# The end of two state-space tiles in one pass on 128 partitions, and the last maxima of an image placed before its last keys

**Profile.** One profiled execution on the slowest core, in us unless ns is written; L12 is line 12 of the kernel. 1 busy time (PEld: TensorE's weight loads), 2 busy tenths in 40 slices (PEclk: granted clock), 3 DMA queues, 4 the chain that ended last, 5 costly groups with the idle time before them and its releaser, 6 DMA issues.

```text
span 11115.4 us, 157096 instructions
## 1 busy us (share of the span) xinstructions
PE 10334.1 (93%) x35559; PEld 3868.1 (35%) x35559; DVE 9431.7 (85%) x12277; ACT 7792.9 (70%) x12782; POOL 8055.7 (72%) x4698
## 2 busy tenths in 40 slices
PE   5999999999999899999999999999999999999998
PEld 2333333333333333333333333333333333333333
DVE  5555555555555699999999999999999999999999
ACT  2434444344443588888888888888888888888888
POOL 6143141340400499999999999999999999999999
PEclk9999999999999999999999999999999999999999
DMA  2011010010100244454455445445544554454445
GB/s 65 11 26 33 4 33 18 20 33 11 26 3 3 107 194 187 194 198 190 187 198 198 187 191 198 194 186 195 198 190 188 198 197 187 191 198 194 186 195 199
DMA packets 406958, 1503.47 MB, mean 135 GB/s; under 512 B 178322, under 2 KB 178450, under 8 KB 266392
## 3 DMA queue, kind: packets, MB, share of 16 engines
q1 hardware_dynamic: 406680, 1500.00, 35.9%
HBM read 1447.68 MB, written 52.15 MB: 135 GB/s over the span
## 4 chain that ended last, share of the span: by engine, by line
PE 40%; issue 12%; DVE 8%; POOL 6%; DVEq 1%; POOLq 0%; ACT 0%; DMA 0%; SPq 0%; ACTq 0%
PE ybank L1454 20%; PE bbank L1444 5%; DVE h L1220 3%; POOL e L1092 3%; POOL ed L1087 3%; PE ubank L1406 2%; PE pbank L1428 2%; DVE bbank L1199 2%; PE vbank L1402 2%; PE vbank L1410 2%; PE ubank L1412 2%; PE vbank L1403 2%; PE ybank L1452 2%; DVE qn L1189 2%; DVE dl L1178 1%
## 5 line engine op out<-in xcount | busy, mean ns | idle before, releaser
L1129 POOL TENSOR_TENSOR pr<-h,cc 128x1024 f32<-128x1024 f32 x2054 | 4843.2, 2358 | 300.4 <-DVE h L1220 151.7
L1454 PE MATMUL ybank<-pr,m_small 128*128 128x512 f32 x8212 | 3889.3, 595 | 326.0 <-POOL pr L1129 326.0
L1220 DVE TENSOR_TENSOR_SCAN h<-da,h,bbank 128x512 f32<-128x512 f32 x3339 | 4147.6, 1260 | 0.0
L368 DVE TENSOR_REDUCE mpart<-s 128x1 f32<-128x512 f32 x2048 | 1345.6, 686 | 1366.3 <-PE s L688 1360.1
L1344 ACT ACTIVATE da<-dl,a 128x512 f32<-128x512 f32 x3342 | 2284.8, 713 | 239.3 <-DVE dl L1178 229.4
L638 ACT ACTIVATE prob<-st 128x512 f32<-128x512 f32 x2048 | 1102.6, 594 | 1887.5 <-PE st L820 1853.9
L1199 DVE TENSOR_TENSOR bbank<-bbank,du 128x512 f32<-128x512 f32 x3340 | 2240.1, 671 | 7.5 <-PE bbank L1444 4.5
L1454 PEld LDWEIGHTS ybank<-pr,m_small 128*128 128x128 f32 x8212 | 1538.2, 190 | 1671.1 <-issue 1049.7
L297 POOL TENSOR_TENSOR qm<-qf,qh 128x512 bf16<-128x512 f32 x56 | 65.0, 1160 | 2041.5 <-ACT qh L613 2041.3
L1444 PE MATMUL bbank<-bcs,selb 96*128 96x512 bf16 x3341 | 1200.2, 384 | 224.2 <-DVE h L1220 223.5
L711 PE MATMUL ob<-prob,vv 128*64 128x512 f32 x4096 | 1039.4, 610 | 0.0
(11 more groups left out here) (164 smaller groups left out, 12492.4 us busy)
## 6 DMA issues: line engine op xcount, KB each, us to landing
cc<-c_rows SPq DMA_DIRECT2D x1032, 1024.0 KB, 8.2
cc<-c_rows SPq DMA_DIRECT2D x258, 768.0 KB, 12.2
upw<-up SPq DMA_DIRECT2D x260, 256.0 KB, 10.9
xin<-x SPq DMA_DIRECT2D x128, 512.0 KB, 6.6
out<-ot SPq DMA_DIRECT2D x256, 128.0 KB, 2.5
zw<-zn_tokens SPq DMA_DIRECT2D x780, 32.0 KB, 11.1
c_rows<-crows SPq DMA_DIRECT2D x258, 38.0 KB
zn_tokens<-znb SPq DMA_DIRECT2D x64, 128.0 KB, 2.0
```

Source lines behind the costliest of these rows:

```text
L368: dve.tensor_reduce(mpart[:, qb * 8 + kc:qb * 8 + kc + 1], s1[t % 2][:, :], AX.X, ALU.max).then_inc(s1_max, 1)
L1129: pool.tensor_tensor(pr[:, pair, :], h[:, n - 1:n + 1, :], cc[par][:, n - 1:n + 1, :], ALU.mult)\
L1220: dve.tensor_tensor_scan(h[:, n, :], decay, inp, h[:, n, TB - 1:TB], ALU.mult, ALU.add).then_inc(scan_done, 1)
L1454: pe.matmul(ybank[:, :], w("ident"), pr[:, n % 8, :], start=False, stop=(n == S - 1))\
```

**Old kernel.**

- time, median of 3: 11116.04 us (11115.11 to 11117.47)
- profiled execution: its time, its span: 11117.08 us, 11115.4 us
- granted TensorE clock, mean: 0.994
- TensorE (PE) busy: 10334.1 us, 93%
- VectorE (DVE) busy: 9431.7 us, 85%
- ScalarE (ACT) busy: 7792.9 us, 70%
- GpSimd (POOL) busy: 8055.7 us, 72%
- state space, 4000 to 7500 us: PE, DVE, ACT, POOL busy: 3240.75, 3488.33, 2988.63, 3346.53 us

**Reference program.**

```python
conv = conv_b                          # 4 taps over xh
for k in range(D_CONV):
    conv = conv + xp[k:k + L] * conv_w[:, k]
xc = jax.nn.silu(conv)
dbc = xc @ x_proj_w.T                  # dt (4), B (16), C (16)
delta = jax.nn.softplus(dt @ dt_proj_w.T + dt_proj_b)
def step(h, t):                        # 128 channels x 16 states
    d, b, c, xt = t
    h = h * jnp.exp(d[:, None] * A) + (d * xt)[:, None] * b[None, :]
    return (h, h @ c)
...
y = (ys + xc * D) * jax.nn.silu(z)
p = (y @ out_proj_w.T) @ proj_w.T + proj_b          # 64 channels
mu, var = mean(p), mean(square(p - mu))
out = silu((p - mu) * rsqrt(var + LN_EPS) * ln_g + ln_b) + x
```

**Modification.** In the state space the end of a tile (projection, square, variance, root, quotient, SiLU, residual) is done once for two tiles, one on partitions 0 to 63 and one on 64 to 127. The gate `yb` has two buffers; the projection of both stands at step 5 of every second tile; the variance goes from `pbank` to `ubank` at step 10; logarithm and root go to step 13, the quotient to step 15 of the tile after. On VectorE `dl` goes from step 11 to 10, on GpSimd `du` from 12 to 10. In the attention ScalarE's and VectorE's negated maxima of the next chunk go ahead of the last sigmoid and keys of the next image, and the last values behind them; the first scores of the next chunk wait for one key chunk less.

```diff
 # attention, VectorE
+                    if ch == NQ - 1 and behind is not None:
+                        shift_row(behind, par)
                     dve.wait_ge(sig_done, g + 1)
...
-                    if ch < NQ - 1:
+                    if ch < NQ - 2:
                         bias_values(ch + 1)
...
+                bias_values(NQ - 1)
 # attention, ScalarE
+                    if ch == NQ - 1 and behind is not None:
+                        shift(behind, par)
                     act.activation(sg[ch % 2][:, :], st[2 * (ch % 2)][:, :], ACT.Sigmoid, bias=w("bq"))\
 # attention, TensorE
-                    if ch < NQ - 1:
+                    if ch == NQ - 1:
+                        own_values(ch)
+                    if ch < NQ - 2:
                         own_values(ch + 1)
...
-                    pe.wait_ge(kb_done, (b + 1) * NQ + NQ)
+                    pe.wait_ge(kb_done, (b + 1) * NQ + NQ - 1)
...
+                    if fresh and u == 0:
+                        pe.wait_ge(kb_done, (b + 1) * NQ + NQ)
                     pe.sem_inc(pe_passed, 1)
                     scores(2 * u + 1)
 # state space, GpSimd
-                if n == 12:
+                if n == 10:
                     pool.wait_ge(dl_done, tau + 1)
                     pool.wait_ge(xc_done, tau + 1)
                     pool.tensor_tensor(du[par][:, :], dl[par][:, :], xc[par][:, :], ALU.mult).then_inc(du_done, 1)
...
-                if n == 4:
-                    residual(g, 1 - s, k)
+                if n == 4 and s == 0:
+                    residual(pair, 1 - pp, k)
 # state space, VectorE
-                if n == 11:
+                if n == 10:
                     dve.wait_ge(rv_done, tau + 1)
...
-                if n == 12:
-                    dve.wait_ge(rs_done, g + 1)
-                    dve.wait_ge(so_done, g + 1)
-                    dve.scalar_tensor_tensor(qn[:, :], pbank[0:64, :], pbc[:, :], rs[:, :], ALU.add,
...
                         for n in range(K, S):
                             step(n, g, s, True)
+                            if n == S - 1 and s == 0:
+                                quotient(pair)
 # state space, ScalarE
+            def roots(pair):
+                act.wait_ge(var_mm, pair + 1)
+                act.activation(sl[:, :], ubank[:, :], ACT.Ln, bias=w("eps")).then_inc(lnr_done, 1)
+                act.wait_ge(lnr_done, pair + 1)
+                act.wait_ge(qn_done, pair)
+                act.activation(rs[:, :], sl[:, :], ACT.Exp, scale=-0.5).then_inc(rs_done, 1)
...
+                if n == -3 and s == 0:
+                    roots(pair)
...
-                if n == 8:
-                    act.wait_ge(pc_mm, g + 1)
-                    act.wait_ge(var_mm, g)
-                    act.activation(sq, pbank[0:64, :], ACT.Square, bias=pbc[:, :]).then_inc(sq_done, 1)
-                if n == 11:
...
+                if n == 8 and s == 1:
+                    act.wait_ge(pc_mm, pair + 1)
+                    act.wait_ge(var_mm, pair + 1)
+                    act.activation(sl[:, :], pbank[:, :], ACT.Square, bias=pbc[:, :]).then_inc(sq_done, 1)
 # state space, TensorE
                 if n == -3:
+                    if pair is not None:
+                        pe.wait_ge(lnr_done, pair + 1)
...
-                    pe.matmul(pbank[0:64, :], wf[:, :], yb[:, :], start=True, stop=True).then_inc(pc_mm, 1)
-                if n == 8:
...
-                    pe.matmul(pbank[64:128, :], w("gavg"), sq, start=True, stop=True).then_inc(var_mm, 1)
+                    for half in range(2):
+                        mm = pe.matmul(pbank[64 * half:64 * half + 64, :], wf[:, :], yb[half][:, :], start=True,
+                                       stop=True)
+                    mm.then_inc(pc_mm, 1)
+                if n == 10:
+                    pe.wait_ge(sq_done, pair + 1)
+                    variances(g)
+            def variances(g):
+                pe.wait_ge(bcs_done, g + 3)
+                pe.wait_ge(ct_done, g + 3)
+                pe.sem_inc(pe_passed, 1)
+                pe.matmul(ubank[:, :], w("gavg"), sl[:, :], start=True, stop=True).then_inc(var_mm, 1)
...
-                            post(n, g)
+                            if s == 1:
+                                post(n, g, pair)
```

More of the change, by code:

```diff
@@ L60 @@
     ("dtb", 128, 1), ("Alog", 128, 16), ("Dv", 128, 1), ("outp", 64, 128), ("proj", 64, 64),
-    ("projb", 64, 1), ("lng", 64, 1), ("lnb", 64, 1), ("cent", 64, 64),
+    ("projb", 64, 1), ("lng", 128, 1), ("lnb", 128, 1), ("cent", 64, 128),
 ]
@@ L438, in mean, with keys_values @@
                                       ALU.mult).then_inc(gap_v, 1)
-            def keys_values(b, p, behind):
+            def keys_values(b, p, behind, par):
                 def bias_values(ch):
@@ L507, in chunk @@
                 if deferred:
-                    keys_values(b + 1, 1 - p, g + 1)
-                if not last:
+                    keys_values(b + 1, 1 - p, g + 1, (j + 1) % 2)
+                elif not last:
                     shift_row(g + 1, (j + 1) % 2)
@@ L544, in _ @@
                     across(ch, k)
-            keys_values(0, 0, None)
+            keys_values(0, 0, None, None)
             for t in range(24, 32):
@@ L588, in round_keys, with keys_queries @@
                 act.copy(ka[p][:, ch * TB:ch * TB + TB], kt[p][:, ch * TB:ch * TB + TB]).then_inc(kh_done, 1)
-            def keys_queries(b, p):
+            def keys_queries(b, p, behind, par):
                 act.wait_ge(tap_v, (b + 1) * NQ * 5)
@@ L640, in chunk @@
                     outputs(g)
-                    keys_queries(b + 1, 1 - p)
-                    shift(g + 1, (j + 1) % 2)
+                    keys_queries(b + 1, 1 - p, g + 1, (j + 1) % 2)
             def image(b, p, first, more):
@@ L652, in _ @@
                     scaled(0, ch, half)
-            keys_queries(0, 0)
+            keys_queries(0, 0, None, None)
             round_keys(0, 0, NQ - 1)
@@ L921, in mamba_phase @@
         wf = sb("wf", [P, 64])
-        pbc = sb("pbc", [64, 1])
+        pbc = sb("pbc", [P, 1])
         aexp = sb("aexp", [P, S])
@@ L928, in mamba_phase @@
         u2 = [sb(f"u2{i}", [P, TB + 4]) for i in range(2)]
-        ures = [sb(f"ures{i}", [64, TB]) for i in range(2)]
+        ures = [sb(f"ures{i}", [P, TB]) for i in range(2)]
         xc = [sb(f"xc{i}", [P, TB]) for i in range(2)]
@@ L945, in mamba_phase @@
         l2 = e1
-        yb = sb("yb", [P, TB])
+        yb = [sb(f"yb{i}", [P, TB]) for i in range(2)]
         sl = sb("sl", [P, TB])
[L948 to L953, removed]
+        rs = sb("rs", [P, TB])
+        qn = sb("qn", [P, TB])
+        so = qn
+        ot = [sb(f"ot{i}", [P, TB]) for i in range(2)]
         h = sb("h", [P, S, TB])
@@ L1048, in spread @@
                   .then_inc(b_in[par], 16)
-            sp.sem_inc(out_dma[1], 16)
+            sp.sem_inc(out_dma[1], 32)
             load(0, 0, 0)
@@ L1057, in _ @@
             with sp.Fori(0, B) as b:
[L1058 to L1061, removed]
-                        sp.wait_ge(u_mm, g + 3)
[L1064 to L1070, removed]
+                with sp.Fori(0, PAIRS // 2) as i:
+                    for u in range(4):
+                        s, pp = u % 2, u // 2
+                        g, pair = b * TPI + i * 4 + u, b * PAIRS + i * 2 + pp
+                        spread(g + 2, s, pair + 2, False)
+                        sp.wait_ge(u_mm, g + 3)
+                        load(g + 4, i * 4 + u + 4, s)
+                        if s == 1:
+                            sp.wait_ge(add_done, pair + 2)
+                            for half in range(2):
+                                sp.dma_start(out[b, :, bass.ds((i * 4 + pp * 2 + half) * TB, TB)],
+                                             ot[pp][64 * half:64 * half + 64, :]).then_inc(out_dma[pp], 16)
+            for pp in range(2):
+                sp.wait_ge(out_dma[pp], 32 * (TILES // 4 + pp))
             for s in range(2):
@@ L1096, in prep, with post, residual @@
                     pool.tensor_tensor(du[par][:, :], dl[par][:, :], xc[par][:, :], ALU.mult).then_inc(du_done, 1)
-            def post(n, g, s, k):
-                if n == 4:
-                    residual(g, 1 - s, k)
[L1102 to L1108, removed]
+            def post(n, s, pair, pp, k):
+                if n == 4 and s == 0:
+                    residual(pair, 1 - pp, k)
+            def residual(pair, q, k):
+                pool.wait_ge(so_done, pair + 1)
+                pool.wait_ge(ures_done, pair * 2)
+                pool.wait_ge(out_dma[q], k * 32)
+                pool.tensor_tensor(ot[q][:, :], so[:, :], ures[q][:, :], ALU.add).then_inc(add_done, 1)
             def inputs(k, g, par, count, first):
@@ L1137, in _ @@
             with pool.Fori(0, B) as b:
-                with pool.Fori(0, PAIRS) as i:
-                    for s in range(2):
-                        g = b * TPI + i * 2 + s
```

(141 more changed lines are left out.)

**Outcome.** About level: a run takes 0.22% more time than it did.

| | before | after |
|---|---|---|
| time, median of 15 | 11116.04 us (11111.16 to 11119.85) | 11139.18 us (11137.00 to 11145.77) |
| ratio, 95% interval | | 1.0022 (1.0014 to 1.0030) |
| profiled execution: time, span | 11117.08, 11115.4 us | 11137.0, 11135.2 us |
| PE, DVE, ACT, POOL busy | 10334.1, 9431.7, 7792.9, 8055.7 us | 10176.0, 9384.9, 7443.6, 7891.0 us |
| first scan of the state space at | 3763.3 us | 3714.2 us |

The kernel is 23 us slower, although every engine has less to do. The last two rows split it (scan 8 is VectorE's scan of a tile's step 8). The first scan comes 49 us earlier. From there to the end of the span the state space takes 7421.0 us, where it took 7352.1: 69 us longer, or 0.54 us for each of its 128 pairs of tiles (0.56 in the pair of the table). 69 - 49 = 20 us is the difference of the two profiled spans; the medians differ by 23 us.

What follows compares the result with a forecast made beforehand. The prediction took VectorE to bound the state space, 3488 of 3500 us busy. It summed 11116 + 51 (later scan 8) - 20 (attention) = 11147 us, range 11065 to 11185.

Steps and rivals of the forecast that it cites:

- VectorE saves 0.65 us for two tiles: State space, VectorE: one tile of two loses a quotient; 83 us over 256 tiles, if nothing else becomes the limit.
- this saving would not arrive: GpSimd's product ends 1.26 us later, delaying TensorE's sums and scan 8; two tiles take 0.4 us more, not 0.65 less.
- The size, 0.4 us for two tiles: State space, path from scan 7 to the next tile's scan 8: grows by 0.4 us, 128 x 0.4 = 51 us.
- my sum, 8012.92 to 8024.95: GpSimd from scan 7's end to the product's new end; TensorE took it up at 8024.54, so sums shift 0.4 us.
- The attention, 20 us: TensorE's seven waits for the negated maxima, 29.9 us in all: 2.8 us of each goes, 20 us together.
- slack on TensorE or ScalarE: On the path to scan 8, slack takes up 0.4 us: 83 + 20 us saved, about 11013 us; faster: 0.24.

**Why the prediction was right.**

The main cause of the slower time is one move on GpSimd: `du` goes from behind the product of steps 10 and 11 to ahead of it. In the kernel before, that move alone, with no tiles paired, cost 70 us (11114.77 to 11185.10). The attention's gain of 51 us, measured alone (11064.17 us), takes most of it back. The paired end of two tiles gained nothing: with `du` early the late product set the pace, and with `du` alone put back behind the product (11073.13 us) VectorE waited for `du` instead, 0.45 us in every tile.

The saving on VectorE is read from this line of the kernel before, the multiplication behind the quotient (the quotient starts at 8021.75):

```profile
8022.40 0.68 DVE L1199 TENSOR_TENSOR bbank<-bbank,du 128x512 f32<-128x512 f32 x1
```

- That VectorE saves 0.65 us for two tiles (from the start of the quotient that goes to the start of the multiplication above), 83 us in all, if nothing else becomes the limit: right. With `du` early and the input of state 15, another multiplication of GpSimd, put behind the product, the kernel took 10979 us, 85 us less than with the attention half alone.
- That this saving would not arrive, since the product ends 1.26 us later and delays TensorE's sums, the decay of the next tile's step 8 and its scan, once for two tiles: right. Scan 8 waited 0.62 us in one tile of two. Putting `du` back only where an even tile is scanned changed nothing clear of noise (11135.5 us, against 11139.2), so the odd tile's late product alone is enough for the cost.
- The size, 0.4 us for two tiles: too small. From the end of scan 7 to the next tile's scan 8 the path grew from 29.25 to 29.81 us, 0.56 us, and two tiles from 57.14 to 57.70; the state space took 69 us more, not 51. Of the 0.56 us, 0.45 lie ahead of TensorE's sums: they started 12.07 us after GpSimd's first product (8032.15 to 8044.22), and 11.62 us before (8012.92 to 8024.54), while my sum, 8012.92 to 8024.95, gave 12.03 us and rounded the shift of 0.41 us down. That a product 1.26 us later delays them by no more is because TensorE used to take it up 0.81 us after it was there. Another 0.10 us are the sums themselves, which took 1.98 us where they had taken 1.88. From the convolution behind them to the start of the decay it is 14.76 us in both kernels.
- The attention, 20 us: too small by more than half. TensorE's wait for the negated maxima fell from 29.9 to 3.4 us, 26.5 us where I had reckoned 20 us. And the matmuls behind those waits had run at a lower granted clock: 0.57 for 4 us behind one of them, where four score blocks took 3.94 us, and 2.26 us when the wait was gone. In the seven windows of 10 us around those waits the granted clock was 0.66 to 0.83 before, 1.00 after; that is at most 19 us more. I had left the clock out. With it, some 4 of the 49 us by which the state space starts earlier are still not explained.
- The two errors, about 20 us too little cost in the state space and 29 us too little gain in the attention, nearly cancelled: that the time of 11139 us lay only 8 us from the forecast of 11147 us is luck.
- The way in which it might have ended faster, slack on TensorE or ScalarE that takes up the delay, did not exist: TensorE had no gap from the late sums to the B and C matmuls of the next tile. And 0.4 us of it would not have been enough. In the kernel that took 10979 us the path from the odd tile's scan 7 to the even tile's scan 8 was 28.58 us long (8054.32 to 8082.90), 1.23 us less than the 29.81 us of the changed kernel.

**What to carry to other kernels.**

An instruction moved earlier on an engine that is 72% busy is not free: everything behind it on that engine moves later, and what counts is the longest path from one tile to the next that passes through it, here through four engines. A saving on the busiest engine arrives only as far as the next loop (the longest path that leads from a step of one tile through other engines to a step of the next) is shorter. So ask first how long that loop is, and shorten it by putting what nobody needs soon (here the input of state 15) behind what the others wait for. A wait on TensorE may cost more than itself: here the matmuls behind waits of some 4 us ran at the lower clock.

**What the runs showed of the hardware that was not expected.**

Four projection matmuls for two tiles, each tile's two with 64 output rows on its own half of `pbank`, took no longer than two for one tile. The timeline of the kernel after, and the line of the kernel before, with two:

```profile
8000.35 1.08 PE L1454 MATMUL pbank<-yb,wf 128*64 128x512 f32 x4
```

```profile
8009.70 1.07 PE L1428 MATMUL pbank<-yb,wf 128*64 128x512 f32 x2
```

The next matmul on TensorE started 1.01 us after the four (8001.36) and 1.00 us after the two (8010.70). So pairing made this projection half as dear, which I had not counted. The Trainium skill's page "TensorEngine Tiling (Array Packing)", section "Key Properties", says that tiles of the array can run their matmuls in parallel; the two lines agree.
